# Group 0's gate projection in two parts, its decay a slot sooner, and 512 KB weight transfers in a fused decoder kernel

**Profile.** One profiled execution on the slowest core, in us unless ns is written; L12 is line 12 of the kernel. 1 busy time (PEld: TensorE's weight loads), 2 busy tenths in 40 slices (PEclk: granted clock), 3 DMA queues, 4 the chain that ended last, 5 costly groups with the idle time before them and its releaser, 6 DMA issues.

```text
span 260.7 us, 5436 instructions; the slowest of 8 cores (257.9 to 260.7 us)
## 1 busy us (share of the span) xinstructions
PE 245.0 (94%) x1945; PEld 182.9 (70%) x1945; DVE 203.2 (78%) x519; ACT 135.7 (52%) x283; POOL 136.8 (52%) x138
## 2 busy tenths in 40 slices
PE   5999888699999999999999999999999999997994
PEld 5776776495968596878688768876896779553432
DVE  3697999649778978797969796988699769977472
ACT  2683677327744774477545764466347644541021
POOL 6474545908383828562865377446746474540100
PEclk9999999869999999999999999999999999999998
DMA  6999999995999499949999999779996291035000
GB/s 177 282 322 339 294 330 328 301 297 178 280 299 319 151 267 314 304 162 280 300 290 316 304 297 326 244 201 297 287 305 178 73 280 41 0 89 155 0 0 23
DMA packets 15484, 60.18 MB, mean 231 GB/s; under 512 B 2241, under 2 KB 2626, under 8 KB 13154
## 3 DMA queue, kind: packets, MB, share of 16 engines
q1 hardware_dynamic: 14944, 59.26, 74.8%
q10 hardware_dynamic: 514, 0.57, 0.8%
HBM read 59.66 MB, written 0.16 MB: 229 GB/s over the span
## 4 chain that ended last, share of the span: by engine, by line
PE 80%; DMA 7%; DVE 5%; issue 2%; ACT 2%; POOL 2%; SPq 1%; DVEq 0%; ACTq 0%
PE ps_p L730 12%; PE ps_p L732 12%; PE ps_p L731 12%; PE ps_o L925 10%; PE ps_g L883 10%; DMA hid_raw<-in_w_hid 7%; PE ps_t L841 6%; PE ps_s L859 4%; PE ps_d L871 3%; PE ps_p L770 2%; PE ps_t L818 2%; DVE cacc L1117 2%; PE ps_o L940 1%; PE ps_t L893 1%; PE ps_g L925 1%
## 5 line engine op out<-in xcount | busy, mean ns | idle before, releaser
L451 POOL TENSOR_TENSOR w_lo<-hid_raw,w_hi 128x512 fp32r<-128x512 f32 x64 | 81.3, 1292 | 81.5 <-ACT w_hi L540 81.5
L1117 DVE SCALAR_TENSOR_TENSOR cacc<-ps_p,small,cacc 128x255 f32<-128x255 f32 (+2 forms) x240 | 92.3, 454 | 31.9 <-ACT cacc L570 31.0
L730 PE MATMUL ps_p<-h_hi,w_hi 128*128 128x256 f32 x288 | 86.1, 299 | 1.4 <-DVE hid L1141 0.8
L732 PE MATMUL ps_p<-h_lo,w_hi 128*128 128x256 f32 x288 | 82.4, 286 | 0.0
L731 PE MATMUL ps_p<-h_hi,w_lo 128*128 128x256 f32 x288 | 82.4, 286 | 0.0
L570 ACT ACTIVATE cacc<-ps_p,small 128x256 f32<-128x256 f32 x80 | 39.2, 541 | 42.6 <-PE ps_p L732 42.5
L730 PEld LDWEIGHTS ps_p<-h_hi,w_hi 128*128 128x128 f32 x288 | 56.1, 195 | 3.0 <-DVE hid L1141 0.9
L731 PEld LDWEIGHTS ps_p<-h_hi,w_lo 128*128 128x128 f32 x288 | 56.2, 195 | 0.0
L732 PEld LDWEIGHTS ps_p<-h_lo,w_hi 128*128 128x128 f32 x288 | 56.1, 195 | 0.0
L578 ACT ACTIVATE ps_p<-cacc 128x512 f32<-128x512 f32 (+1 forms) x40 | 22.8, 569 | 45.8 <-DVE cacc L1117 45.8
L540 ACT ACTIVATE w_hi<-hid_raw 128x512 fp32r<-128x512 f32 x64 | 36.6, 624 | 4.5 <-DMA hid_raw<-in_w_hid 4.5
(11 more groups left out here) (197 smaller groups left out, 276.7 us busy)
## 6 DMA issues: line engine op xcount, KB each, us to landing
hid_raw<-in_w_hid SPq DMA_DIRECT2D x16, 1024.0 KB, 11.4
gate_raw<-in_w_gate SPq DMA_DIRECT2D x32, 512.0 KB, 7.4
wo_raw<-in_w_out SPq DMA_DIRECT2D x32, 512.0 KB, 6.9
bc_raw<-in_w_bc SPq DMA_DIRECT2D x8, 512.0 KB, 10.0
rows<-acs_rows SPq DMA_DIRECT2D x14, 128.0 KB, 9.7
ctx_raw<-in_ctx SPq DMA_DIRECT2D x1, 1024.0 KB, 14.2
wup<-in_w_up SPq DMA_DIRECT2D x1, 1024.0 KB, 11.0
xt<-in_x_win ACTq DMA_DIRECT2D x1, 256.0 KB, 3.7
```

What stands on the lines that cost most here:

```text
L451: nc.gpsimd.tensor_tensor(w_lo[:, n % WRING, :], raw_of(n)[0], w_hi[:, n % WRING, :].bitcast(F32), ALU.subtract).then_inc(w_lo_made, 1)
L730: nc.tensor.matmul(dst, hi, h_hi[:, k, :], start=first, stop=False)
L732: return nc.tensor.matmul(dst, hi, h_lo[:, k, :], start=False, stop=last)
L1117: nc.vector.scalar_tensor_tensor(out=dst, in0=seen, scalar=conv_all[:, g, c, TAPS - 1 - j:TAPS - j], in1=dst, op0=ALU.mult, op1=ALU.add).t ...
```

**Old kernel.**

| What | Value |
|---|---|
| time, median of 3 (lowest to highest) | 262.34 us (261.91 to 262.52) |
| profiled execution, its own time | 262.43 us |
| its span, slowest of 8 cores (all: 257.9 to 260.7) | 260.7 us |
| TensorE / VectorE / ScalarE / GpSimd busy | 94% / 78% / 52% / 52% |
| mean granted TensorE clock of the slowest core; of cores 3 and 4 (spans 259.0, 257.9 us) | 0.983; 1.000 |
| DMA over the span | 60.18 MB, 231 GB/s |
| bytes moved by 35 us (sum of the stretches: rate times length) | 10.0 MB |
| context load: issue, landing after the issue | 48.60 us, 14.2 us |
| last transposes of slot 9 on the chain that ended last | 68.08 us |
| TensorE's gate projection of group 0 | 18.33 us, 3.65 us long |
| last C product of slot 5 (group 1) begins | 40.0 us |

**Task.**

```python
h = x * rsqrt(mean(x*x) + eps) * norm_w
gate, hBC, dt = split(h @ in_proj_w.T)             # 8192, 8192 + 2*8*128, 128 columns
hid, B, C = split(silu(causal_conv(hBC, conv_w, conv_b)))
dt = softplus(dt + dt_bias); A_cs = cumsum(-exp(A_log) * dt)
Y_diag = ((C @ B.T) * exp(A_cs_i - A_cs_j) * causal) @ (hid * dt)   # per head, among own tokens
y = Y_diag + Y_off + D * hid
y = group_rmsnorm(y * silu(gate)) * gnorm_w        # 8 groups of 1024 channels
out = residual + y @ out_proj_w.T
```

**Patch.** Group 0's gate blocks 0 and 1 are still projected in slot 1; blocks 2 and 3 move to slot 5, behind the B and C products of group 1. Their loads stand behind the hidden weights of group 0 in the queue. Hidden weights come in transfers of two tiles (512 KB, ring of 6) instead of four (1 MB, ring of 3). The first differences (VectorE) and the decay (ScalarE) of group 0 move from slot 5 to slot 4, its `mix_cb` from the end of slot 5's VectorE work to its beginning, and GpSimd's two steps on `mix` ahead of its low parts in slot 5. ScalarE makes the high part of tile 1 before the step sizes, and `decay(0)` now comes behind the high parts of its slot.

```diff
-HRAW = 3
+HRAW = 6
@@ queue
             load_bc(0)
             load_hid(0, 0)
-            gate_blocks(0, KT)
             load_hid(0, 1)
+            gate_blocks(0, KT // 2)
+            load_hid(0, 2)
+            load_hid(0, 3)
+            gate_blocks(KT // 2, KT)
...
             load_bc(1)
             load_hid(1, 0)
+            load_hid(1, 1)
             gate_blocks(KT, QRAW)
-            load_hid(1, 1)
+            load_hid(1, 2)
+            load_hid(1, 3)
             load_gate(1)
             load_wo(0)
@@ GpSimd
-                if i == 0 and g > 1 and has(g - 1):
+                if i == 0 and has(g - 1):
                     steps_mixed(g - 1)
                     skip_mixed(g - 1)
                 low_parts(k + 2)
                 if k == 0:
                     residual()
-                if i == 0 and g == 1:
-                    steps_mixed(g - 1)
-                    skip_mixed(g - 1)
@@ ScalarE
             act_pre.did(nc.scalar.activation(conv_flat, conv_flat, ACT.Copy, scale=0.5), "conv_half")
+            high_part(1)
...
-                high_parts(1)
+                high_part(2)
...
-                if k == SLOTS:
-                    decay(0)
                 if k:
                     high_parts(k + 2)
+                if k == SLOTS - 1:
+                    decay(0)
@@ TensorE
-            def project_gate(g):
+            def project_gate(g, parts=range(KT)):
                 past(pe, gate_made, g)
-                for k in range(KT):
+                for k in parts:
...
+                    if c == 0:
+                        project_gate(c, range(KT // 2, KT))
                     if has(c):
                         turn_duo(c, 3, DUO3)
...
                 if k == 1:
-                    project_gate(g)
+                    project_gate(g, range(KT // 2))
@@ VectorE
+                if k == SLOTS - 1:
+                    first_differences()
                 if k == SLOTS:
-                    first_differences()
+                    mix_cb(0)
...
                     if c == 0:
-                        mix_cb(c)
                         silu_gate(c)
```

More of the change, by code:

```diff
@@ L152, in decoder_program @@
         bc_raw = put("bc_raw", [P, 2, 2, D_MODEL])
-        hid_raw = put("hid_raw", [P, HRAW, 4, D_MODEL])
+        hid_raw = put("hid_raw", [P, HRAW, 2, D_MODEL])
         gate_raw = put("gate_raw", [P, QRAW, GCH])
@@ L321, in raw_of @@
                 return bc_raw[:, g % 2, 0, :], bc_in[g % 2], 16 * (g // 2 + 1)
-            m = 2 * g + (t - 1) // 4
-            return hid_raw[:, m % HRAW, (t - 1) % 4, :], hid_in[m % HRAW], 16 * (m // HRAW + 1)
+            m = DUOS * g + (t - 1) // 2
+            return hid_raw[:, m % HRAW, (t - 1) % 2, :], hid_in[m % HRAW], 16 * (m // HRAW + 1)
         def turn_bank(g, at):
@@ L337, in load_bc, with load_hid @@
                 sp.dma_start(bc_raw[:, g % 2], w_bc[g]).then_inc(bc_in[g % 2], 16)
[L339 to L343, removed]
+            def load_hid(g, d):
+                m = DUOS * g + d
+                before, part = divmod(m - HRAW, DUOS)
+                past(sp, w_lo_made, TILES * before + 1 + 2 * (part + 1))
                 sp.dma_start(hid_raw[:, m % HRAW], w_hid[m]).then_inc(hid_in[m % HRAW], 16)
@@ L395, in _ @@
                     load_hid(g + 1, 0)
+                    load_hid(g + 1, 1)
                 if g > 1:
@@ L399, in _ @@
                     load_bc(g + 1)
-                    load_hid(g + 1, 1)
+                    load_hid(g + 1, 2)
+                    load_hid(g + 1, 3)
                     load_rows(g + 1)
@@ L530, in _, with high_part @@
             act_pre.did(nc.scalar.activation(warm[:], half_f[:], ACT.Exp), "warm")
+            def high_part(n):
+                raw, loaded, count = raw_of(n)
+                act.wait_ge(loaded, count)
+                if n >= WRING:
+                    g, t = divmod(n - WRING, TILES)
+                    act.wait_ge(proj_made, slot(g, -1 if t == 0 else (t - 1) // 2) + 1)
+                nc.scalar.activation(w_hi[:, n % WRING, :], raw, ACT.Copy).then_inc(w_hi_made, 1)
             def high_parts(k):
                 for n in tiles_of(k):
[L534 to L540, removed]
+                    high_part(n)
             act.wait_ge(small_in, 16)
@@ L1486, in stationary @@
         return rows.reshape(n, P, KT, P).transpose(0, 3, 2, 1).reshape(n, P, D_MODEL)
-    w_hid = stationary(w[d_inner:2 * d_inner]).reshape(2 * GROUPS, 4, P, D_MODEL).transpose(0, 2, 1, 3)
+    w_hid = stationary(w[d_inner:2 * d_inner]).reshape(DUOS * GROUPS, 2, P, D_MODEL).transpose(0, 2, 1, 3)
     w_b = stationary(w[2 * d_inner:2 * d_inner + GROUPS * P])
```

**Forecast.** In the first 60 us TensorE was taken as not yet the limit, with VectorE busy nearly throughout and the late context as new bound. Waits gave -0.2 us, the clock drop +1.9 us: 264.0 us, range 260.6 to 266.6.

**Outcome.** The kernel now needs 4.0% more time.

The changed kernel takes 272.85 us (median of 4, 271.62 to 273.73) against 262.43 us before on the same chip; the ratio is 1.0401, 95% interval 1.0374 to 1.0428. It is 10.4 us slower. The profiled execution took 272.54 us with a span of 270.8 us; the cores lie between 266.8 and 270.8 us, against 257.9 to 260.7 before, so the loss is on every core. Medians here are over all executions of a kernel; ratios and intervals leave out those in which one die of the chip ran at a lower clock. TensorE's busy time is almost the same (246.0 us against 245.0), and its share falls from 94 to 91%.

What follows compares the result with a forecast made beforehand.

Steps and rivals of the forecast that it cites:

- the size of the context's delay: Loads behind SyncE's blocked queue: 7.9 MB take 24 us, so the context lands at 65.3 us instead of about 62.8.
- the new block: SyncE's queue: gate loads issued at 20.4 us wait for projections in slot 5, near 40.5 us; DMA idle about 6 us.
- the chain behind it: Slots 8 and 9: ScalarE scales the late context before the tanh; about 2.6 us more, TensorE goes on at 67.9 us.
- the gain of the first 60 us: Before slot 9: earlier weights and mask bring TensorE to its last transposes 5 to 6 us before the present 68.1 us.
- the length of the new wait: Slot 9: TensorE, ready sooner, waits about 6 us behind the late context and ScalarE's tanh.
- what the clock takes after it: After the wait in slot 9: TensorE's clock likely drops again, costing half to all of 3.4 us.
- The rival, 260.3 us: Context lands early enough, or its wait costs little without a second clock drop: 2 us gain stays; faster given 0.30.

**Why the prediction was wrong.**

**The outcome and its cause.** The kernel became 10.4 us slower (272.85 against 262.43 us). The cause is that splitting the gate projection keeps two gate buffers occupied until slot 5: the loads into them block SyncE's in-order queue, and the DMA engines stand idle from about 37 to 45 us. The context then lands at 73.1 us instead of 62.8, and ScalarE waits for it ahead of a tanh that TensorE needs. Four numbers show it. With the gate move alone, in the kernel before, the time was 271.8 us. With the gate move taken out of the changed kernel it was 263.1 us. With the gate move kept and only the two blocked loads put further back it was 263.7 us. With the queue still blocked and the context handled one group later it was 264.2 us. The kernel before took 262.9 us beside these four. The step of the prediction that failed is the size of the context's delay: it had the context land at 65.3 us, and it landed at 73.1, of which 3.4 us come from a later release of the queue and 4.4 us from slower transfers behind it.

**Right: the direction, the new block and the chain behind it.** The prediction gave slower the larger chance (0.58) and named the chain: blocked loads, idle DMA engines, late context, ScalarE's tanh, TensorE's transposes in slot 9. It gave about 6 us of idle DMA engines; there were 8. From the landing to the transposes it gave 2.6 us; the trace has 2.7 (73.1 to 75.86).

**Right in kind, too large for most cores: the gain of the first 60 us.** It said that the sooner mask would remove a 3.2 us wait and the low clock after it, and that TensorE would be ready for slot 9's transposes 5 to 6 us sooner. Wait and low clock are gone: TensorE runs at full clock from 50 to 60 us. But on the slowest core it is ready at 65.0 us, only 3 us sooner than the 68.1 of before; on cores 0 and 5 it is 5.6 to 5.7 us sooner, on the other five 0 to 2.2. Two things were missed. With two of four gate blocks gone from slot 1, TensorE waits there for group 0's C, 3.5 us on the slowest core, and loses some clock (0.83 from 20 to 30 us). And six of eight cores start their first convolution later than before; cores 0 and 5 do not. The forecast time hangs on the context and not on this gain, so it is not what put it wrong. With the two blocked loads put further back and the context handled a group later, timed on another chip, the changed kernel's cores 0 and 1 (the two of that chip with the highest clock) ran some 3 us shorter than those of the kernel before with the later context.

**Wrong: the size of the context's delay, "65.3 us instead of about 62.8".** This term is what put 264.0 us in place of 272.85. It came out as 73.1 us, 7.8 us later than forecast, in two parts. The queue was let go at 44.9 us and not at about 41.5, since on the slowest core the moved projection began at 42.55 us: 3.4 us. The prediction had put the moved projection near 40.5 us, next to where the C products end in the kernel before, and had no term for a slower start; on this core the first convolution began at 20.3 us against 15.9 before. The rest is the rate: 7.9 MB from 44.9 to 73.1 us is 279 GB/s, where 330 had been put in, the best stretches of the kernel before; from 35 to 60 us that kernel moved 308. A rate of 330 gives 23.8 us for these bytes, 279 gives 28.2: 4.4 us. From 58.6 us on the next gate blocks and hidden weights were issued while the context was still under way. But the engines moved only 297 GB/s in all in these 28.2 us, or 8.4 MB, so at most 0.5 MB of the newer loads went ahead of it, about 1.7 us. The other 2.7 us are engines that moved less than 330; after the hole the stretches show 247, 286 and 290 GB/s, and why is open.

**Wrong: the length of the new wait. Right: what the clock takes after it.** It forecast TensorE's wait as about 6 us; it was 10.8: the transposes came 8.0 us later than forecast (75.9 against 67.9), and TensorE was ready for them about 3 us later. The clock came back at 0.50, the lower of its two levels (1.2 of 2.4 GHz). From the transposes of slot 9 to the output projection it takes 5.2 us (75.86 to 81.08), where before it took 2.9 (68.08 to 70.96): 2.3 us, in the forecast range of half to all of 3.4. So the sum is 7.8 for the late transposes and 2.3 for the clock, 10.1 us, which is the difference of the spans (270.8 less 260.7). The forecast sum was -0.2 and +1.9. The Trainium skill says in "TensorE: Matmul & The Clock Gate", section "What's actually happening", that the clock is gated by how busy the engine has been and that activity releases it. The trace agrees: with TensorE idle from 65.0 us the clock is 1.00 from 65 to 70 us and 0.53 from 70 to 75, and with TensorE at work again 0.50 from 75 to 80, then 0.95 and 1.00 in the next two stretches of 5 us.

**The rival, 260.3 us, a context that lands early enough.** It did not come about in the changed kernel. Even with no hole the context lands at 61.5 to 64.4 us, and the faster start only makes ScalarE wait for it: 4.2 to 6.2 us with the gate projection put back whole, at 263.1 us. The prediction missed this second limit. Seven of eight cores already waited for the context before, for 0.2 to 4.0 us; the slowest core, whose page it was read from, is the one that did not.

**What to carry to other kernels.**

Moving a consumer later moves the release of its buffer, and in an in-order queue the price is paid by whatever stands behind the load that refills it: follow the queue to the first load that some engine waits for, and see what that engine does next. When that is so, mend the order of the loads before giving up the change: with two loads put further back the change took 263.7 us instead of 272.85. Take the rate for a row of several loads from the mean of such a row and not from its best stretches (308 GB/s against 330 here). And ask what limits the stage once the wait that one removes is gone; look at the other cores' waits too, as the slowest core can be the only one that does not show the next limit.

**What was not expected of the hardware.**

A wait that is only shifted can cost the clock again at its new place. On its slowest core the changed kernel with the gate projection whole ran from 50 to 60 us at 1.00, where the kernel before had 0.66, and from 60 to 70 us at 0.72, where that had 1.00, and took the same time. But the same wait does not cost the same on every core. In the kernel before the wait for the mask is the same on all eight cores (3.2 us for weight loads, 2.3 for products), and the clock from 50 to 60 us is 0.66 to 0.87 on six of them and 1.00 on cores 3 and 4. In the kernel with the gate projection whole, cores 0 and 1 waited up to 2.6 us at a time in this part and stayed at 1.00.

The first loads of the changed kernel moved less on the slowest core, 189 GB/s in the first 10 us against 218, and its first convolution began at 20.3 us instead of 15.9. It is not this core alone: in the five kernels with the new start the first convolution begins at 16.9 to 21.0 us over all cores, in the three with the old one at 15.9 to 17.7. Whether the order of the first loads, their size or ScalarE's new order at the start does it was not tried. It is not the main cause of the loss, as the kernel with the gate projection whole starts as late (16.9 to 20.4 us) and takes 263.1 us. But where the queue is blocked it adds to the block: the changed kernel's cores 0 and 5 began at 17.1 us, had the context at 68.5 and 69.1 us and have the shortest spans, 266.8 and 267.1 us, where the slowest core has 73.1 and 270.8 us.
